# Masking a pair's other row on VectorE instead of with TensorE products, in an attention LSTM with a small mixture of experts

## The chip, the cores and the metric

The kernel runs on one core of one Trainium2 chip. The metric is the device time of one execution in microseconds (us); the time given is the median of several executions. Lower is better.

## The reference

For 64 rows b, an LSTM with attention runs over 128 steps t. H = D = 128, and each row has its own context of 77 vectors.

```python
def attend(h):
    q = h @ Wq.T
    scores = jnp.einsum('bc,bsc->bs', q, context)
    alpha = jax.nn.softmax(scores, axis=-1)
    ctx = jnp.einsum('bs,bsc->bc', alpha, context)
    return jnp.tanh(jnp.concatenate([ctx, h], axis=-1) @ Wout.T + b_out)

def step(carry, x_t):
    h, c, attn = carry
    inp = jnp.concatenate([x_t, attn], axis=-1)
    gates = inp @ W_ih.T + b_ih + h @ W_hh.T + b_hh
    i, f, g, o = jnp.split(gates, 4, axis=-1)
    c = jax.nn.sigmoid(f) * c + jax.nn.sigmoid(i) * jnp.tanh(g)
    h = jax.nn.sigmoid(o) * jnp.tanh(c)
    attn_out = attend(h)
    return (h, c, attn_out), attn_out
```

The input of a step is the layer norm of x. Behind the recurrence stand the residual, a second layer norm, a gate that picks two of eight experts for each row b from the mean over t, and the sum of the experts' gelu outputs with these gates, added to the residual.

## The kernel before

The kernel is written with one instruction stream for each engine and semaphores between them. The order of each stream is fixed by hand, and an engine works through its stream in that order.

*Preparation.* The contexts are multiplied once by Wq (the keys, L697, copied by ScalarE in L401 with a factor 0.5) and by a part of Wout (the values, L703). Keys of two rows b form a pair: the 77 + 77 columns of a pair (`PC` = 154) are one matrix for the score product.

*The recurrence.* The 64 rows are cut into two groups g of 32 (`G` = 2, `NB` = 32). A step does both, interleaved. For each group:

- gates: bias and x products (`x_gates`, L723 and L726) for the next step, the products of the attention output (`attn_gates`, L734), and those of h (`h_uses`, L743, L746), all into one bank; then tanh on ScalarE (L410), the state on VectorE (L534, L537), tanh (L415), h and its transpose on VectorE (L546, L549)
- scores (`scores`, L759): for each of 16 pairs one fp32 product (two instructions each) of h with the keys of the pair, into `ps_row`, where 4 quadrants of 32 partitions hold 8 rows each. Row `32 j + r` is one of the two rows of its pair, but the product fills all 154 columns, so half of them belong to the other row of the pair. They must not count in the softmax.
- the mask: ahead of the scores, `open_scores` (L752) writes -1e30 into the other row's columns by a bf16 product of two constants, `par` and `big`, one for each quadrant, and the scores are added to it
- softmax: VectorE takes the negated maximum of each row from PSUM (`row_max`, L530); ScalarE takes the exponential from PSUM with that as its bias, and its sum (`exps`, L405)
- `transpose_exp` (L767, L770) brings the exponentials into the other layout, VectorE places them (`place_weights`, L542) and takes 1/sum (L553), and the value products follow (`tail_values`, L777, and `values`, L784); VectorE scales them (L558), `transpose_attn` (L792) and a tanh (L419) give the attention output, which the next step's L734 reads

Between the mask and the second group's x products PE also does the transposes for the two layer norms: in even steps x and y (L799, L805), in odd steps z (L814).

VectorE's order within a step is: `c_terms` and `h_out` of both groups, `row_max` of group 0, layer-norm work (L563, L470, L474 in even steps, L578, L480 in odd ones), `row_max` of group 1, then `place_weights` and 1/sum of group 0, those of group 1, and the scaling. PE's order around the change is this:

```python
                if t >= 1:
                    attn_gates(kb, t, 1)
                for g in range(G):
                    open_scores(g)
                ...
                if t + 1 < T:
                    pe.wait_ge(s_tg, kb + 1)
                    x_gates(t + 1, 1)
                scores(ka, 0)
                scores(kb, 1)
                transpose_exp(ka, 0)
                h_uses(0, t == T - 1)
                tail_values(ka, 0)
```

*The experts* come after the recurrence (L887, L451, L452, L654 and a part on GpSimd); nothing of them is touched.

Of the kernel before, what the change touches and what calls it, by code (L numbers as in the profile page):

```python
# [7 lines left out]
ALU = mybir.AluOpType  # L8
ACT = mybir.ActivationFunctionType
AX_X = mybir.AxisListType.X  # L10
F32 = mybir.dt.float32
BF16 = mybir.dt.bfloat16
# [5 lines left out]
G = 2  # L18
NB = B // G
NC = NB // 2  # L20
J = 4
R = NB // J
NP = R // 2
# [4 lines left out]
PC = 2 * S  # L28
# [3 lines left out]
U = 2  # L32
STEPS2 = T // U
TURNS = T * G
BIG = -1e30
FG = 4
FTILES = B // FG
FV = FG - 1
# [5 lines left out]
C_FOLD = C_SEL2 + NB  # L44
C_MASK = C_FOLD + B
C_OWN = C_MASK + 2
C_PAR = C_OWN + 2 * NB
C_BIG = C_PAR + R
C_ONE = C_BIG + PC
C_ALL = C_ONE + NB  # L50

# [6 lines left out]
def constants():  # L58
    c = np.zeros((128, C_ALL), np.float32)
    c[:, C_ID:C_ID + 128] = np.eye(128)  # L60
    for pair in range(NC):
        for half in range(2):
            row = 32 * (pair // NP) + 2 * (pair % NP) + half
            c[row, C_SEL + half * NC + pair] = 1
            c[row, C_SEL2 + 2 * pair + half] = 1
    for r in range(128):
        c[r, C_FOLD + r % B] = 1.0 / T
    c[32:, C_MASK + 0] = -1
    c[64:, C_MASK + 1] = -1
    c[:, C_OWN:C_OWN + NB] = 1  # L70
    for i in range(NP):
        for j in range(J):
            first = C_OWN + NB + R * j + 2 * i
            c[32 * i:32 * i + TC, first:first + 2] = 1
    for parity in range(2):
        c[parity, C_PAR + parity:C_PAR + R:2] = 1
    for col in range(PC):
        half = col // SA if col < 2 * SA else (col - 2 * SA) // SB
        c[1 - half, C_BIG + col] = BIG
    c[[0, 32, 64], C_ONE:C_ONE + NB] = 1  # L80
    return c


def xattn_moe(nc, x_tbd, ctx_dup, w_gates, b_ih, b_hh, w_q, w_out, b_out,
              gate_w, gate_b, expert_w, expert_b, consts, out):
    x_tb = x_tbd.rearrange("t b d -> (t b) d")
    with ExitStack() as ctx:
        def sb(name, shape, dt):
            return ctx.enter_context(nc.sbuf_tensor(name, shape, dt))
# [4 lines left out]
        cst = sb("cst", [128, C_ALL], F32)  # L94
        ident = cst[:, C_ID:C_ID + 128]
        sel = cst[:, C_SEL:C_SEL + NB]
        sel2 = cst[:, C_SEL2:C_SEL2 + NB]
        fold = cst[:, C_FOLD:C_FOLD + B]
        own = cst[:, C_OWN:C_OWN + 2 * NB]

        def mask(n):
# [6 lines left out]
        keys = sb("keys", [128, PAIRS, PC], F32)  # L108
# [13 lines left out]
        bhi = sb("bhi", [128, 4, 128], BF16)  # L122
        b3 = sb("b3", [128, J, 4, 32], BF16)
        ones = sb("ones", [128, NB], BF16)
        par = sb("par", [128, R], BF16)
        big = sb("big", [128, PC], BF16)
        onesf = sb("onesf", [B, 128], F32)
        bo = sb("bo", [128, 1], F32)
        ew = sb("ew", [128, E, 128], F32)
# [10 lines left out]
        hT = [sb(f"hT{g}", [128, PAD + NB], F32) for g in range(G)]  # L140
        neg_max = [sb(f"neg_max{g}", [128, 1], F32) for g in range(G)]
        expo = [sb(f"expo{g}", [128, PC], F32) for g in range(G)]
        den = [sb(f"den{g}", [128, 1], F32) for g in range(G)]
        rden = [sb(f"rden{g}", [128, 1], F32) for g in range(G)]

# [43 lines left out]
        ps_row = [bank[2 + g][:, 0:PC] for g in range(G)]  # L189
# [17 lines left out]
        s_kc = sem("keys_copied")  # L207
# [10 lines left out]
        s_mx = sem("neg_max_ready")  # L218
# [155 lines left out]
        def _(act):  # L374
# [15 lines left out]
            copy_xT(0)  # L390


            for n in range(10):
                act.wait_ge(s_kp, n + 1)
                if n < 8:
                    to, part = keys[:, 4 * n:4 * n + 4, 0:2 * SA], bank[n % 2][:, :]
                    part = part.rearrange("p (q c) -> p q c", q=4)
                else:
                    to = keys[:, 16 * (n - 8):16 * (n - 7), 2 * SA:]
                    part = bank[n % 2][:, 0:NC * TC].rearrange("p (q c) -> p q c", q=16)  # L400
                act.activation(to, part, ACT.Copy, scale=0.5).then_inc(s_kc, 1)  # L401

            def exps(k, g):
                act.wait_ge(s_mx, k + 1)
                act.activation(expo[g][:, :], ps_row[g], ACT.Exp, bias=neg_max[g][:, 0:1],  # L405
                               accum_out=den[g][:, :]).then_inc(s_ex, 1)

            def gates_tanh(k, g):
# [46 lines left out]
        def _(dve):  # L455
# [5 lines left out]

                dve.memset(bank[2 + g][:, :], 0.0).then_inc(s_ms, 1)
            dve.wait_ge(s_kw, 48)
            dve.tensor_copy(par[:, :], cst[:, C_PAR:C_PAR + R])
            dve.tensor_copy(big[:, :], cst[:, C_BIG:C_BIG + PC])
            dve.tensor_copy(ones[:, :], cst[:, C_ONE:C_ONE + NB]).then_inc(s_ms, 1)

            def ln1_stats(n):
# [58 lines left out]

            def row_max(k, g):
                dve.wait_ge(s_sc, k + 1)
                dve.tensor_reduce(neg_max[g][:, :], ps_row[g], AX_X, ALU.max, negate=True).then_inc(s_mx, 1)  # L530

            def c_terms(k, g):
                dve.wait_ge(s_tg, k + 1)
# [144 lines left out]
        def _(pe):  # L678
            mm = pe.matmul
# [5 lines left out]
            for n in range(10):  # L685
                g, c = divmod(4 * n, NC) if n < 8 else (n - 8, 0)
# [13 lines left out]
                for q in range(4):  # L700
# [4 lines left out]
                    else:  # L705
                        for i in range(NP):
                            last = mm(bank[2 + n % 2][32 * i:32 * i + TC, 128 * q:128 * q + 128],
                                      ctx_tails[:, g * NC + NP * q + i, :, :].rearrange("p f s -> p (f s)"), wo[:, :],
                                      start=True, stop=True)
# [5 lines left out]
            def rows_of(j, rows):  # L715
                return slice(32 * j, 32 * j + rows)
# [29 lines left out]
                    mm(ps_atT[g][quadrant(q), :], wh[:, quadrant(q)], of_h, start=is_last, stop=False,  # L746
                       skip_group_check=True)

            def open_scores(g):

                for j in range(J):
                    mm(ps_row[g][rows_of(j, R), :], par[:, :], big[:, :], start=True, stop=False, skip_group_check=True)  # L752

            def scores(k, g):
                pe.wait_ge(s_hT, k + 1)
                for i in (3, 2, 1, 0):
                    for j in range(J):
                        width = 2 * i + 2
                        last = mm(ps_row[g][rows_of(j, width), :], pair_of(hT[g], j * NP + i, i),  # L759
                                  keys[:, g * J * NP + j * NP + i, :], start=False, stop=(i == 0),  # L760
                                  skip_group_check=True)
                last.then_inc(s_sc, 1)

# [59 lines left out]
            for t in range(T):  # L823
                ka, kb = 2 * t, 2 * t + 1
                if t >= 1:
                    attn_gates(ka, t, 0)
                    h_uses(1, False)
                    transpose_attn(kb - 2, 1)
                if t + 1 < T:
                    pe.wait_ge(s_tg, ka + 1)  # L830
                    x_gates(t + 1, 0)
                if t >= 1:
                    attn_gates(kb, t, 1)
                for g in range(G):
                    open_scores(g)
                if t % 2 == 0 and t // 2 + 1 < STEPS2:
                    transpose_x(t // 2 + 1)
                if t % 2 == 0 and t >= 2:
                    transpose_y(t // 2 - 1, t // 2 - 2)
                if t % 2 == 1 and t >= 5:  # L840
                    transpose_z(t // 2 - 2, t // 2)
# [8 lines that stand above are left out]
                values(0, (3, 2))  # L850
                transpose_exp(kb, 1)
                values(0, (1, 0)).then_inc(s_vl, 1)
                tail_values(kb, 1)
                values(1, (3, 2))
                transpose_attn(ka, 0)
                values(1, (1, 0)).then_inc(s_vl, 1)
# [83 lines left out]
```

## Time and profile before

| | us |
|---|---|
| median of 3 runs | 1214.45 |
| their range | 1210.28 to 1215.88 |
| the profiled execution | 1207.23 |
| its span, first to last instruction | 1205.4 |

| engine | busy us | share of the span |
|---|---|---|
| PE (matmul) | 1147.2 | 95% |
| VectorE (DVE) | 677.1 | 56% |
| ScalarE (ACT) | 465.4 | 39% |
| GpSimd (POOL) | 240.1 | 20% |

The recurrence takes the span from about 40 to 1070 us, 8 us a step. In the profile PE is TensorE's matmul side, PEld its weight loads, DVE VectorE, ACT ScalarE and POOL GpSimd. L752 is line 752 of the kernel. "expo<-bank,neg_max" names what an instruction writes and what it reads, with the numbers of buffers left out. The ends of matmuls are modelled, so a busy PE is not PE at its peak. "x8" says how many instructions a line merges, and the time in brackets is how long the engine sat idle ahead of it, with the instruction that ended the wait.

### The profile page before, as it was taken

The numbers are of one execution on the slowest core, as the hardware profiler recorded it, in microseconds if no ns is written. First come the engines' busy times: TensorE is split into PE (matmuls) and PEld (weight loads), VectorE is DVE, ScalarE is ACT, GpSimd is POOL, SyncE is SP. The second block draws the span as 40 slices with busy tenths as digits, with TensorE's granted clock in tenths as the row PEclk, the third lists the DMA queues.
The fourth block names the chain that finished last, engine by engine and source line by source line (L and its number), as shares of the span: only waits on it lengthen the run. The fifth ranks groups of instructions, "written<-read, shape, count | busy, mean of one in ns | idle before, by whom it ended". The sixth has DMA issues, their size and how long they took to land.

```text
span 1205.4 us, 77979 instructions
## 1 busy us (share of the span) xinstructions
PE 1147.2 (95%) x35514; PEld 818.6 (68%) x35514; DVE 677.1 (56%) x2969; ACT 465.4 (39%) x1677; POOL 240.1 (20%) x584
## 2 busy tenths in 40 slices
PE   4999999999999999999999999999999999979998
PEld 2677767777777777777777776777777777744443
DVE  4455555555455555555555555455555555549998
ACT  1333333333333333333333333333333333329887
POOL 1011111111111111111111111111111111109997
PEclk9999999999999999999999999999999999989999
DMA  5000000000000000000000000000000000001222
GB/s 225 8 11 13 13 12 13 13 14 13 11 14 13 11 14 13 13 12 13 13 14 11 13 14 10 13 14 11 14 13 13 14 11 13 9 23 44 71 76 74
DMA packets 25465, 28.27 MB, mean 23 GB/s; under 512 B 3248, under 2 KB 19888, under 8 KB 24624
## 3 DMA queue, kind: packets, MB, share of 16 engines
q1 hardware_dynamic: 24416, 21.85, 5.7%
q8 instruction: 279, 4.57, 1.6%
q10 hardware_dynamic: 720, 1.44, 0.3%
q14 instruction: 50, 0.41, 0.1%
HBM read 19.08 MB, written 4.19 MB: 19 GB/s over the span
## 4 chain that ended last, share of the span: by engine, by line
PE 87%; DVE 6%; ACT 3%; issue 3%; DMA 1%; POOL 0%; SPq 0%; POOLq 0%
PE bank L759 23%; PE bank L784 19%; PE bank L887 9%; PE bank L734 8%; PE bank L777 8%; PE bank L726 4%; PE bank L723 4%; DVE neg_max L530 3%; ACT tg L410 2%; DVE aw L542 2%; PE bank L792 1%; PE bank L752 1%; PE bank L799 1%; PE bank L814 1%; DMA xa<-in_x_tbd 1%
## 5 line engine op out<-in xcount | busy, mean ns | idle before, releaser
L784 PE MATMUL bank<-vals,aw 128*8 128x128 f32 (+3 forms) x8192 | 304.7, 273 | 4.3 <-issue 3.7
L759 PE MATMUL bank<-keys,hT 128*8 128x154 f32 (+3 forms) x8192 | 293.0, 293 | 0.5 <-issue 0.4
L759 PEld LDWEIGHTS bank<-keys,hT 128*8 128x8 f32 (+3 forms) x8192 | 204.4, 88 | 59.8 <-issue 2.1
L784 PEld LDWEIGHTS bank<-vals,aw 128*8 128x8 f32 (+3 forms) x8192 | 204.2, 88 | 13.2 <-issue 10.4
L419 ACT ACTIVATE ctx_attn<-bank,bo 128x32 f32<-128x32 f32 x256 | 73.7, 288 | 281.7 <-PE bank L792 274.3
L405 ACT ACTIVATE expo<-bank,neg_max 128x154 f32<-128x154 f32 x256 | 100.0, 391 | 209.5 <-DVE neg_max L530 209.5
L558 DVE TENSOR_SCALAR vs<-bank,rden 128x128 f32<-128x128 f32 x256 | 89.7, 351 | 122.0 <-PE bank L784 106.9
L542 DVE TENSOR_TENSOR aw<-bank,cst 128x64 f32<-128x64 f32 x256 | 57.4, 224 | 132.5 <-PE bank L770 132.5
L530 DVE TENSOR_REDUCE neg_max<-bank 128x1 f32<-128x154 f32 x256 | 81.5, 318 | 81.4 <-PE bank L759 74.8
L328 POOL TENSOR_SCALAR ve<-mv 128x1 f32<-128x1 f32 x64 | 14.3, 223 | 523.4 <-DVE mv L474 523.4
L734 PE MATMUL bank<-wg,ctx_attn 128*32 128x128 f32 x2032 | 113.4, 284 | 4.1 <-issue 1.1
L777 PE MATMUL bank<-tails,aw 128*8 128x128 f32 x2048 | 104.9, 274 | 10.0 <-DVE aw L542 0.9
L887 PE MATMUL bank<-zT,ew 128*128 128x512 f32 x256 | 113.8, 598 | 0.0
L410 ACT ACTIVATE tg<-bank 128x128 f32<-128x128 f32 x256 | 71.1, 278 | 109.5 <-PE bank L734 108.7
L743 PE MATMUL bank<-wg,hT 128*32 128x128 f32 x2032 | 107.7, 274 | 0.2 <-issue 0.2
L726 PE MATMUL bank<-wg,xT 128*32 128x128 f32 x2048 | 103.2, 273 | 1.1 <-issue 0.9
L546 DVE SCALAR_TENSOR_TENSOR h<-tg,tc 128x32 f32<-128x32 f32 x256 | 49.2, 192 | 77.9 <-ACT tc L415 77.9
L654 DVE SCALAR_TENSOR_TENSOR acc<-bank,tile_gates,acc 128x128 f32<-128x128 f32 x336 | 91.8, 342 | 0.0
L415 ACT ACTIVATE tc<-tg 128x32 f32<-128x32 f32 x256 | 58.6, 229 | 81.5 <-DVE tg L537 81.0
L534 DVE SCALAR_TENSOR_TENSOR terms<-tg 128x64 f32<-128x64 f32 x256 | 57.7, 225 | 57.3 <-ACT tg L410 56.5
L734 PEld LDWEIGHTS bank<-wg,ctx_attn 128*32 128x32 f32 x2032 | 45.3, 108 | 59.6 <-ACT ctx_attn L419 56.4
L887 PEld LDWEIGHTS bank<-zT,ew 128*128 128x128 f32 x256 | 47.7, 192 | 56.0 <-DVE acc L654 27.8
(104 smaller groups left out, 1681.4 us busy)
## 6 DMA issues: line engine op xcount, KB each, us to landing
ctx_attn<-in_ctx_dup SPq DMA_DIRECT2D x4, 1024.0 KB, 12.0
xb<-in_x_tbd SPq DMA_DIRECT2D x64, 64.0 KB, 1.9
xo<-in_x_tbd SPq DMA_DIRECT2D x16, 256.0 KB, 2.7
out<-res SPq DMA_DIRECT2D x16, 256.0 KB, 2.0
xa<-in_x_tbd SPq DMA_DIRECT2D x63, 64.0 KB, 1.8
wf<-in_w_gates ACTq DMA_DIRECT2D x1, 832.0 KB, 11.8
ew<-in_expert_w SPq DMA_DIRECT2D x1, 512.0 KB, 15.0
cst<-in_consts SPq DMA_DIRECT2D x1, 258.0 KB, 4.6
```

Of the source, the lines that this page charges most:

```text
L405: act.activation(expo[g][:, :], ps_row[g], ACT.Exp, bias=neg_max[g][:, 0:1], accum_out=den[g][:, :]).then_inc(s_ex, 1)
L410: act.activation(tg[g][:, 0:4, :].rearrange("p m h -> p (m h)"), ps_gates[g], ACT.Tanh)\
L530: dve.tensor_reduce(neg_max[g][:, :], ps_row[g], AX_X, ALU.max, negate=True).then_inc(s_mx, 1)
L558: dve.tensor_scalar(vs[g][:, :], ps_val[g], rden[g][:, 0:1], None, ALU.mult).then_inc(s_vs, 1)
L654: dve.scalar_tensor_tensor(out=acc[:, n % 2, q:q + 1, :], in0=bank[k % 4][:, q * T:(q + 1) * T].unsqueeze(1), scalar=tile_gates[:, n % 2, ...
L726: last = mm(ps_gates[g][quadrant(q), :], of_x, wg[:, 0, q, :, :], start=False, stop=False, skip_group_check=True)
L734: last = mm(ps_gates[g][quadrant(q), :], of_attn, wg[:, 1, q, :, :], start=False, stop=True, skip_group_check=True)
L743: mm(ps_gates[g][quadrant(q), :], of_h, wg[:, 2, q, :, :], start=False, stop=False, skip_group_check=True)
L759: last = mm(ps_row[g][rows_of(j, width), :], pair_of(hT[g], j * NP + i, i), keys[:, g * J * NP + j * NP + i, :], start=False, stop=(i == 0 ...
L777: mm(ps_val[g][rows_of(j, R), :], aw[g][:, PAD + NB + R * j:PAD + NB + R * (j + 1)], tails[:, g * J + j, :], start=True, stop=False, skip_ ...
L784: last = mm(ps_val[g][rows_of(j, width), :], pair_of(aw[g], j * NP + i, i), vals[:, g * J * NP + j * NP + i, :], start=False, stop=(i == 0 ...
L887: pe.matmul(bank[k % 4][:, :], ew[:, e, :], zT[:, n * FG:(n + 1) * FG, :].rearrange("p b t -> p (b t)"), start=True, stop=True).then_inc(s ...
```

## The change

TensorE's mask products (`open_scores`) go. The first score product of each quadrant now opens its accumulation itself. The keys are stored negated (factor -0.5), so the scores are negated. VectorE's reduction becomes an instruction that adds the mask, +1e30 at the other row's columns, to the scores from PSUM, writes the sum of 128x154 to a new SBUF tile `masked`, and takes the minimum of each row in the same pass; the minimum of the negated scores is the negated maximum. The exponential reads `masked` with the factor -1. The mask is kept in fp32 for all 128 partitions in the constants, and the two bf16 copies of constants ahead of the loop go.

```diff
-BIG = -1e30
+BIG = 1e30
@@
     for col in range(PC):
         half = col // SA if col < 2 * SA else (col - 2 * SA) // SB
-        c[1 - half, C_BIG + col] = BIG
+        for j in range(J):
+            c[32 * j + 1 - half:32 * j + R:2, C_BIG + col] = BIG
@@
+        big = cst[:, C_BIG:C_BIG + PC]
@@
-        par = sb("par", [128, R], BF16)
-        big = sb("big", [128, PC], BF16)
@@
+        masked = [sb(f"masked{g}", [128, PC], F32) for g in range(G)]
@@
-                act.activation(to, part, ACT.Copy, scale=0.5).then_inc(s_kc, 1)
+                act.activation(to, part, ACT.Copy, scale=-0.5).then_inc(s_kc, 1)
 
             def exps(k, g):
                 act.wait_ge(s_mx, k + 1)
-                act.activation(expo[g][:, :], ps_row[g], ACT.Exp, bias=neg_max[g][:, 0:1],
+                act.activation(expo[g][:, :], masked[g][:, :], ACT.Exp, bias=neg_max[g][:, 0:1], scale=-1.0,
                                accum_out=den[g][:, :]).then_inc(s_ex, 1)
@@
-            dve.tensor_copy(par[:, :], cst[:, C_PAR:C_PAR + R])
-            dve.tensor_copy(big[:, :], cst[:, C_BIG:C_BIG + PC])
@@
             def row_max(k, g):
                 dve.wait_ge(s_sc, k + 1)
-                dve.tensor_reduce(neg_max[g][:, :], ps_row[g], AX_X, ALU.max, negate=True).then_inc(s_mx, 1)
+
+                dve.tensor_tensor_reduce(masked[g][:, :], ps_row[g], big, 1.0, 3e38, ALU.add, ALU.min,
+                                         neg_max[g][:, :]).then_inc(s_mx, 1)
@@
-            def open_scores(g):
-
-                for j in range(J):
-                    mm(ps_row[g][rows_of(j, R), :], par[:, :], big[:, :], start=True, stop=False, skip_group_check=True)
-
@@
-                                  keys[:, g * J * NP + j * NP + i, :], start=False, stop=(i == 0),
+                                  keys[:, g * J * NP + j * NP + i, :], start=(i == NP - 1), stop=(i == 0),
                                   skip_group_check=True)
@@
-                for g in range(G):
-                    open_scores(g)
```

## Rows read from the trace of the kernel before

**Rows 1.** The page: busy time, granted clock in 40 slices, chain by line.

```profile
PE 1147.2 (95%) x35514; PEld 818.6 (68%) x35514; DVE 677.1 (56%) x2969; ACT 465.4 (39%) x1677; POOL 240.1 (20%) x584
...
PEclk9999999999999999999999999999999999989999
...
PE bank L759 23%; PE bank L784 19%; PE bank L887 9%; PE bank L734 8%; PE bank L777 8%; PE bank L726 4%; PE bank L723 4%; DVE neg_max L530 3%; ACT tg L410 2%; DVE aw L542 2%; PE bank L792 1%; PE bank L752 1%; PE bank L799 1%; PE bank L814 1%; DMA xa<-in_x_tbd 1%
```

**Rows 2.** Timeline (start us, us), even step, between gate products and x products.

```profile
507.15 0.42 PE L734 MATMUL bank<-wg,ctx_attn 128*32 128x128 f32 x8
...
507.40 0.32 PE L752 MATMUL bank<-big,par 128*8 128x154 bf16 x8
...
507.65 0.28 ACT L410 ACTIVATE tg<-bank 128x128 f32<-128x128 f32 x1 [0.16 <-PE bank L734]
...
507.81 0.27 PE L805 MATMUL bank<-cst,ctx_attn 128*128 128x128 f32 x1
...
508.01 0.24 PE L723 MATMUL bank<-b,ones 128*32 128x128 bf16 x4
```

**Rows 3.** Timeline, the odd step behind it, same place.

```profile
515.71 0.28 ACT L410 ACTIVATE tg<-bank 128x128 f32<-128x128 f32 x1 [0.39 <-PE bank L734]
...
516.04 0.24 PE L723 MATMUL bank<-b,ones 128*32 128x128 bf16 x4
```

**Rows 4.** Waits of the run: us in total, times, longest us.

```profile
PEld bank L723 <- ACT tg L410: 37.8, 211, 0.6
```

**Rows 5.** Timeline, even step, from the scores to the values.

```profile
509.59 0.32 DVE L530 TENSOR_REDUCE neg_max<-bank 128x1 f32<-128x154 f32 x1 [0.45 <-PE bank L759]
...
509.94 0.39 ACT L405 ACTIVATE expo<-bank,neg_max 128x154 f32<-128x154 f32 x1 [1.12 <-DVE neg_max L530]
...
510.23 0.19 ACT L405 ACTIVATION_READ_ACCUMULATOR expo<-bank,neg_max 128x1 f32 x1
510.34 0.18 DVE L474 BATCH_NORM_AGGREGATE mv<-st 128x2 f32<-128x6 f32 x1
...
510.56 0.24 PE L770 MATMUL bank<-cst,expo 128*26 128x32 f32 x8
...
510.64 0.32 DVE L530 TENSOR_REDUCE neg_max<-bank 128x1 f32<-128x154 f32 x1
...
510.88 0.23 DVE L542 TENSOR_TENSOR aw<-bank,cst 128x64 f32<-128x64 f32 x1
...
511.02 0.15 DVE L553 RECIPROCAL rden<-den 128x1 f32<-128x1 f32 x1
...
511.16 0.41 PE L777 MATMUL bank<-tails,aw 128*8 128x128 f32 x8
...
511.71 0.24 PEld L767 LDWEIGHTS bank<-cst,expo 128*32 128x32 f32 x8
...
511.88 0.24 PE L770 MATMUL bank<-cst,expo 128*26 128x32 f32 x8
...
512.20 0.23 DVE L542 TENSOR_TENSOR aw<-bank,cst 128x64 f32<-128x64 f32 x1 [1.03 <-PE bank L770]
```

**Rows 6.** Groups by line and shape: busy us, mean ns | idle us, releasers.

```profile
L405 ACT ACTIVATE expo<-bank,neg_max 128x154 f32<-128x154 f32 x256 | 100.0, 391 | 209.5 <-DVE neg_max L530 209.5
...
L530 DVE TENSOR_REDUCE neg_max<-bank 128x1 f32<-128x154 f32 x256 | 81.5, 318 | 81.4 <-PE bank L759 74.8
L419 ACT ACTIVATE ctx_attn<-bank,bo 128x32 f32<-128x32 f32 x256 | 73.7, 288 | 281.7 <-PE bank L792 274.3
L410 ACT ACTIVATE tg<-bank 128x128 f32<-128x128 f32 x256 | 71.1, 278 | 109.5 <-PE bank L734 108.7 <-PE bank L726 0.9
...
L415 ACT ACTIVATE tc<-tg 128x32 f32<-128x32 f32 x256 | 58.6, 229 | 81.5 <-DVE tg L537 81.0
...
L542 DVE TENSOR_TENSOR aw<-bank,cst 128x64 f32<-128x64 f32 x256 | 57.4, 224 | 132.5 <-PE bank L770 132.5
...
L563 DVE TENSOR_TENSOR y<-bank,xb 128x128 f32<-128x128 f32 x64 | 18.0, 281 | 1.4 <-PE bank L805 1.4
```

More of the change, by code:

```diff
@@ L46 @@
 C_OWN = C_MASK + 2
-C_PAR = C_OWN + 2 * NB
-C_BIG = C_PAR + R
+C_BIG = C_OWN + 2 * NB
 C_ONE = C_BIG + PC
@@ L74, in constants @@
             c[32 * i:32 * i + TC, first:first + 2] = 1
-    for parity in range(2):
-        c[parity, C_PAR + parity:C_PAR + R:2] = 1
     for col in range(PC):
         half = col // SA if col < 2 * SA else (col - 2 * SA) // SB
-        c[1 - half, C_BIG + col] = BIG
+        for j in range(J):
+            c[32 * j + 1 - half:32 * j + R:2, C_BIG + col] = BIG
     c[[0, 32, 64], C_ONE:C_ONE + NB] = 1
```

## The prediction

> **What bounds the kernel now.** I read the page first. PE is busy for 95% of the span, its clock is granted in full through the whole recurrence, and the chain of work that ended last runs mostly through the score products (L759), the value products (L784) and the gate products (L723, L726, L734) [rows 1]. Line L752, the mask products that the change removes, has about 1% of that chain, L530, the reduction that it replaces, 3%. One percent of 1205 us is 12 us and 3% is 36 us, so both sides of the change look as if they were on the path. But a chain that follows PE back from instruction to instruction counts work that PE does while it would have waited anyway. So I read the timeline of one even step for what each wait ends on, and of odd and even steps at other places of the run. What lies ahead of the 128 steps and behind them hardly changes.
>
> Two places count. The first is PE's stretch between the second group's gate products (L734) and the next products for that group (L723). L723 waits until ScalarE's tanh (L410) has read the same bank. The tanh runs from 507.65 to 507.93, L752 from 507.40 to 507.72, two transposes follow it, and L723 begins at 508.01 [rows 2]. In an odd step the tanh ends at 515.99 and L723 begins at 516.04 [rows 3]. Over the run, PE's weight loads waited for that tanh 211 times out of 255 [rows 4]. So here the tanh is what ends last, and L752 stands in its shadow.
>
> The second place is the turn from scores to values [rows 5]. The first group's scores are complete at about 509.55; its reduction (L530) takes 509.59 to 509.91, its exponential (L405) and the readout of the sum end at 510.42, the transposing products (L767, L770) end at 510.80, VectorE places the weights (L542) at 510.88, and PE goes on with L777 at 511.16. PE had nothing left but the h products and waited. VectorE cannot begin L542 before 510.88 for another reason as well: the second group's L530 stands ahead of it in its queue, from 510.64 to 510.96, and the next instruction starts some 0.08 us before the end of the one in front. L770's end plus 0.08 gives 510.88 too (the second group's L542, with an empty queue, starts at 512.20, also 0.08 after its L770 ends at 512.12). The two paths tie, in odd steps as well, and both hold PE.
>
> **The change part by part.**
>
> *The mask products go.* 8 products a step, 1024 in all, with an extent of 0.32 us a step [rows 2]. By the first place the tanh covers them: what starts it, the end of L734, does not depend on them, since they are issued behind it. What is left is the even step's L723: it begins 0.08 us after the tanh's end, where the odd step shows 0.05 [rows 2, 3]. The even step has two transposes in the shadow, and the last still streams at 508.08. With L752 gone they end earlier: 0.03 us x 64 = 1.9 us gained. The bounds are 0 and the chain's share: the 1% is rounded, so at most 1.5% or 18 us, 0.14 us a step, if each L752 were truly paid. I take 1.9, since the tanh wait is shown directly.
>
> *Opening flags, negated keys, the mask kept as fp32.* The score products are the same in number and size. The scale of the ten key copies is an immediate before and after. The exponential gets an immediate scale; L415, the row I price it from, has one too. Two casts ahead of the loop fall away in front of a 5.9 us wait for a weight DMA. All at nothing, ends 0 and 0.2 us.
>
> *VectorE's reduction becomes add, minimum and a write of 128x154.* No row shows this operation. L530, the reduction alone, takes 318 ns [rows 6]. Two-operand additions from PSUM and SBUF into SBUF take 224 ns for 64 columns and 281 for 128 [rows 6]; carried on at (281-224)/64 = 0.89 ns a column, 154 columns cost 304. So the stream itself costs 304 to 318; I take 318, since the operation also folds a row to one value. The minimum must then be delivered as a second, 128x1 result. The nearest rows are on ScalarE, which does this with a separate readout of 0.19 us that ends 0.09 us after its main instruction (509.94 + 0.39 = 510.33 against 510.42), and on VectorE a 128x1 reciprocal (L553) behind L542, which ends 0.06 us after it [rows 5]. Ends: -0.014 us (304, delivery free) and +0.153 (delivery not overlapped, at L553's 0.15). I take x = +0.06, from the row on VectorE.
> The Trainium skill ("VectorE: DVE Perf Modes", Two Vector instructions with no wait between them) says that an operation that also writes out its accumulator is two instructions, the main one and a read. No row of this trace has one on VectorE; by it the free delivery of the lower end would be unlikely, and the sum would stay near the value taken.
>
> *The exponential reads SBUF in place of PSUM.* L405 costs 391 ns for 154 columns and L419 288 for 32, both with a bias pointer: 0.844 ns a column. L410, a tanh from PSUM without one, takes 278 for 128, hence 278 - 96 x 0.844 = 197 for 32. L415, a tanh from SBUF of 32, takes 229 [rows 6]. So y = +0.032 us. Ends 0 and 0.04.
> The Trainium skill ("VectorE: DVE Perf Modes", The TRN2 errata) gives ScalarE 224 cycles plus the columns from SBUF against 172 from PSUM at 1.2 GHz, an estimate of 0.043 us a call; the rows say 0.032. With the page's figure the sum would be 1.4 us higher.
>
> *Where x and y land.* The first group's path takes both: reduction, exponential, transposing products, L542. The second group's reduction delays the same L542 by x alone. The larger counts: x + y = 0.092 us a step, with nothing behind it on PE to hide it, since PE already waits there. 128 x 0.092 = 11.8 us. The second group's own exponential is later by x + y as well. As in the first group, its readout should end 0.51 us after the reduction, at 511.47, and PE asks for it from 511.71 on, behind the first group's values, a moment that moves too [rows 5]: nothing. Queued behind the first L530 in even steps are L563, L470 and L474, which end at 510.52; the second L530 starts at 510.64 when its scores are there. That leaves 0.12 us and the overlap of 0.08: at x = 0.06 free, at x = 0.15 about free.
>
> *The sum.* +11.8 - 1.9 = +9.9 us on the profiled execution, 1207.2 to 1217.1. That execution lies 7.2 us below the median of the three times. Carried to the median: 1214.45 + 9.9 = 1224.3, 0.8% up.
>
> **The rivals.**
>
> *R1, the delivery is exposed.* If the minimum can be read only after the stream has drained, x = 0.153 and the step grows by 0.185: 23.7 - 1.9 = +21.8, 1236. It decides from x about 0.10. For it: a fold over 154 columns is complete only with the last, and no row of VectorE shows how soon after that it can be read. Should the stream also run at less than a column a cycle, it goes beyond this.
>
> *R2, the delivery costs nothing.* One instruction, at 304 ns: x = -0.014, x + y = 0.018, 2.3 - 1.9 = +0.4, 1215. For it: L530 delivers a 128x1 result within its 318 ns. Against it: that result is its only one, and here both are written.
>
> *R3, the other side: PE's time counts in full.* If PE's stretch between L734 and L723 is bound by its own instructions and not by the tanh, each step gains what the chain books for L752, 0.14 us, 18 us in all: with the main case's cost, 11.8 - 18 = -6, 1208. It decides when L752's cost a step exceeds x + y. For it: the chain. Against it: L723's waits [rows 3, 4], and the 0.05 us after the tanh.
>
> *R4, not doing what it says.* The products are plainly gone. The mask could move the cost only if the two-bank operation were slower for its second source, which is R1's size. No own chance.
>
> **How the numbers follow.** Main case 0.50, R1 and beyond 0.20, R2 0.20, R3 0.10. The prediction is the main case, 1224. The range leaves out the far part of R3 and what lies beyond R1: 1210 to 1237. A measurement of this kernel tells a change from none at about 0.5%, 6 us. Slower by more than that are R1 and most of the main case (it falls under 6 us only if x is below 0.03): 0.64. Within 0.5%: R2 and the rest of the main case, 0.27. Faster: R3 without its near part, 0.09.
>
> **What would show it.** On VectorE, the new L530's instruction and, if there is one, its readout: their ends together 0.38 us after the start. On ScalarE, L405 at 423 ns instead of 391. PE's waits for the exponential ahead of L767 and for L542 ahead of L777 longer by some 0.09 us a step together. L723 about 0.05 us after the tanh in even and odd steps, and the time from L734 to L723 otherwise unchanged. The prediction is wrong if L723 moves up by 0.1 us or more (R3), if the new instruction ends within 0.32 us (R2), or if L405 gets no slower.

## The result, and the profile after

The changed kernel takes 1202.32 us in the median of 5 runs (1200.94 to 1206.15), against 1214.45 us before (1210.28 to 1221.31 in 5 runs beside it): ratio 0.9915, 95% interval 0.9889 to 0.9941. The ratio compares all the runs and says 0.9% faster, about 10 us (the two medians alone lie 12 us apart), where 0.8% slower was forecast and the range began at 1210.

The profiled executions show little of this difference. That of before took 1207.23 us, less than any timed run; that of after 1206.15, the slowest of its five. Only their parts can be compared.

The page of the changed kernel, the lines that answer to [rows 1] (its L733, L753, L778, L528 and L404 are L734, L759, L784, L530 and L405 of before):

```profile
PE 1137.7 (94%) x34490; PEld 789.5 (66%) x34490; DVE 684.7 (57%) x3223; ACT 474.0 (39%) x1677; POOL 239.7 (20%) x584
...
PEclk9999999999999999999999999999999999979999
...
PE bank L753 23%; PE bank L778 19%; PE bank L879 9%; PE bank L733 9%; PE bank L771 8%; PE bank L722 5%; PE bank L725 4%; ACT tg L409 4%; DVE masked L528 3%; DVE aw L541 2%; PE bank L793 1%; PE bank L786 1%; PE bank L742 1%; DMA xa<-in_x_tbd 1%; PE bank L761 1%
```

PE has 1024 products and 1024 weight loads fewer. Where the chain had L752 it now has more of the tanh (L409 4% for 2%): the tanh's wait did not go away with the work that had stood in it. PE's weight loads behind it now wait 53.4 us in all where [rows 4] have 37.8:

```profile
PEld bank L722 <- ACT tg L409: 53.4, 217, 0.7
```

The timeline of an even step, same place as [rows 2]:

```profile
505.78 0.43 PE L733 MATMUL bank<-wg,ctx_attn 128*32 128x128 f32 x8
...
506.27 0.28 ACT L409 ACTIVATE tg<-bank 128x128 f32<-128x128 f32 x1 [0.16 <-PE bank L733]
...
506.30 0.27 PE L799 MATMUL bank<-cst,ctx_attn 128*128 128x128 f32 x1
...
506.60 0.24 PE L722 MATMUL bank<-b,ones 128*32 128x128 bf16 x4
```

From the tanh's end to L722 it is now 0.05 us, 0.08 before; from L733's start to L722's 0.82 for 0.86. The second place, which answers to [rows 5]:

```profile
508.18 0.32 DVE L528 CUSTOM_DVE_ANT_0 masked<-bank,cst 128x154 f32<-128x154 f32 x1 [0.42 <-PE bank L753]
508.43 0.08 DVE L528 DVE_READ_ACCUMULATOR2_ANT neg_max<- 128x1 f32 x1
...
508.54 0.42 ACT L404 ACTIVATE expo<-masked,neg_max 128x154 f32<-128x154 f32 x1 [1.09 <-DVE neg_max L528]
...
508.87 0.19 ACT L404 ACTIVATION_READ_ACCUMULATOR expo<-masked,neg_max 128x1 f32 x1
...
509.19 0.24 PE L764 MATMUL bank<-cst,expo 128*26 128x32 f32 x8
...
509.23 0.32 DVE L528 CUSTOM_DVE_ANT_0 masked<-bank,cst 128x154 f32<-128x154 f32 x1
...
509.51 0.23 DVE L541 TENSOR_TENSOR aw<-bank,cst 128x64 f32<-128x64 f32 x1
...
509.79 0.41 PE L771 MATMUL bank<-tails,aw 128*8 128x128 f32 x8
```

The minimum is delivered by a second instruction of 0.08 us, which starts 0.07 us before the end of the main one and so ends with it. From the first reduction to the exponential it is 0.36 us for 0.35; from the second to L541 0.28 for 0.24; from the first reduction to L771 1.61 for 1.57. By shape, as in [rows 6]:

```profile
L404 ACT ACTIVATE expo<-masked,neg_max 128x154 f32<-128x154 f32 x256 | 108.6, 424 | 202.3 <-DVE neg_max L528 202.3
...
L528 DVE CUSTOM_DVE_ANT_0 masked<-bank,cst 128x154 f32<-128x154 f32 x256 | 81.6, 319 | 75.9 <-PE bank L753 69.8
...
L528 DVE DVE_READ_ACCUMULATOR2_ANT neg_max<- 128x1 f32 x256 | 21.2, 83 | 0.0
```

None of this gives 10 us. So I took the length of every step from the timeline (start of the first group's tanh to its next start, 125 steps). The shortest eighth of the steps, odd and even apart, gives a **clean step**; what the loop takes beyond 125 clean steps are the **pauses**.

| profiled execution | clean step, odd / even | the 125 steps as run | pauses |
|---|---|---|---|
| before | 7.79 / 7.83 us | 1007.6 us | 31.3 us |
| after | 7.84 / 7.84 us | 1002.6 us | 22.6 us |

The clean step has become longer, by 0.05 and 0.01 us (4 us in all). The gain is in the pauses, 8.7 us between these two executions. By the medians it must be more: 0.9915 is 10.3 us, and 10.3 + 4 = 14 us. A pause looks like this in the timeline, first before, then after the change:

```profile
748.89 0.27 PE L784 MATMUL bank<-vals,aw 128*2 128x128 f32 x1 [0.71 <-issue]
748.89 0.08 PEld L784 LDWEIGHTS bank<-vals,aw 128*2 128x2 f32 x1 [1.00 <-issue]
```

```profile
513.19 0.11 PEld L733 LDWEIGHTS bank<-wg,ctx_attn 128*32 128x32 f32 x2 [0.62 <-issue]
513.19 0.30 PE L733 MATMUL bank<-wg,ctx_attn 128*32 128x128 f32 x2 [0.35 <-issue]
```

PE stops in the middle of a run of equal products, waits for nothing that the profile shows, and goes on. The page's DMA part has the stream behind it, before and after:

```profile
q8 instruction: 279, 4.57, 1.6%
```

```profile
q8 instruction: 271, 4.44, 1.6%
```

8 packets and 0.13 MB less for 2048 PE instructions: 64 bytes an instruction, 256 to a packet of 16 KB. 2 x 35514 PE instructions are 4.55 MB, so this queue carries PE's own stream. The lines of the loop make 546 PE instructions a step before (34975 products, each with its load, over 128 steps) and 530 after. A clean step of 7.81 us would want 70 a microsecond; the loop as a whole gets 67.8 (546 in 8.06 us). My theory is therefore that **PE's instructions come too slowly for the pace of the step**, and that a shorter stream runs out less often.

The traces show it directly. I counted PE's instructions (weight loads, products, semaphore instructions) from the first in the trace on, over 106 to 122 steps of each loop. A weight load is called late when it starts over 0.15 us later behind the one ahead of it than is usual, by the median, at its place in the step. In the kernels with pauses most late loads stand at one and the same place of each 256 instructions: the first load from count 193 on. In the step they stand all over, in 9 to 13 different lines of the kernel, so what they share is the place in the stream, as if a 16 KB packet ended there. Both pauses shown above stand there, at counts 194 and 193 of their 256.

| kernel | times that PE passed this place | late there | us late there | us late elsewhere |
|---|---|---|---|---|
| before | 251 | 85 | 34.1 | 7.1 |
| changed | 249 | 56 | 24.1 | 5.7 |
| e1_no_mask | 244 | 75 | 32.9 | 6.7 |
| e3_two_products | 253 | 57 | 22.7 | 7.0 |
| e4_tiny_products | 257 | 86 | 32.2 | 8.4 |
| e9_delay | 249 | 59 | 23.9 | 4.0 |
| e10_more_tiny | 251 | 138 | 62.2 | 7.2 |
| e5_h_merged | 241 | 2 | 0.4 | 2.2 |
| e6_merged | 192 | 0 | 0.0 | 3.3 |

The kernels e1 to e10 are those of the next section. The microseconds lie somewhat above the pauses, as a part of a late start can be made up where PE would wait next anyway.

The packets of q8 fit. Exactly one of them lands between two passes of the place. In the kernel before, a late PE goes on 1.40 us after that landing (median; 1.27 to 1.52 in the middle 80%), and in none of the kernels sooner than 1.19 us after it. A packet takes 0.88 to 1.48 us, and where it takes longer, a late PE goes on later by as much (0.98 us for each us, by a straight line through the 85 cases).

Late is the stretch that asks for more than the mean: the 256 instructions ahead of a late load would have taken 3.28 us in the median, those ahead of the others 3.81. From one pass to a late next one it is 3.72 us, in medians 1.1 from the pass to the start of the next packet, 1.1 for the packet and 1.4 from its landing to PE's going on. From this follows an estimate of 69 instructions a microsecond for the supply (256 in 3.72 us). What starts a packet, and why 1.4 us pass behind its landing, no run shows.

The Trainium skill ("Runtime: NRT & Kernel Launch", Instruction fetch mechanics) also has blocks of 16 KiB with 256 instructions, and calls the cost of crossing into the next one mostly hidden. The count agrees with the 256, and not with the hiding: here the pauses are 2 to 3% of the loop.

### The profile page after: what moved, and what is told of

It is laid out like the page before. It is cut to its first block, busy times and chain, and to the rows that moved or that the text cites. A ratio compares the mean times of both kernels' runs of the same rounds, so it can differ in the third digit from the quotient of the medians.

```text
span 1204.4 us, 76185 instructions
## 1 busy us (share of the span) xinstructions
PE 1137.7 (94%) x34490; PEld 789.5 (66%) x34490; DVE 684.7 (57%) x3223; ACT 474.0 (39%) x1677; POOL 239.7 (20%) x584
## 4 chain that ended last, share of the span: by engine, by line
PE 85%; DVE 6%; ACT 4%; issue 3%; DMA 1%; POOL 0%; SPq 0%; POOLq 0%; DVEq 0%
PE bank L753 23%; PE bank L778 19%; PE bank L879 9%; PE bank L733 9%; PE bank L771 8%; PE bank L722 5%; PE bank L725 4%; ACT tg L409 4%; DVE masked L528 3%; DVE aw L541 2%; PE bank L793 1%; PE bank L786 1%; PE bank L742 1%; DMA xa<-in_x_tbd 1%; PE bank L761 1%
## 5 line engine op out<-in xcount | busy, mean ns | idle before, releaser
L778 PE MATMUL bank<-vals,aw 128*2 128x128 f32 (+3 forms) x8192 | 298.7, 273 | 1.4 <-issue 1.4
L753 PE MATMUL bank<-keys,hT 128*8 128x154 f32 (+3 forms) x8192 | 292.0, 294 | 0.0
L753 PEld LDWEIGHTS bank<-keys,hT 128*8 128x8 f32 (+3 forms) x8192 | 202.0, 88 | 60.3 <-DVE hT L548 0.2
L778 PEld LDWEIGHTS bank<-vals,aw 128*8 128x8 f32 (+3 forms) x8192 | 203.2, 88 | 5.8 <-issue 3.6
L404 ACT ACTIVATE expo<-masked,neg_max 128x154 f32<-128x154 f32 x256 | 108.6, 424 | 202.3 <-DVE neg_max L528 202.3
L541 DVE TENSOR_TENSOR aw<-bank,cst 128x64 f32<-128x64 f32 x256 | 57.5, 225 | 134.4 <-PE bank L764 134.2
L528 DVE CUSTOM_DVE_ANT_0 masked<-bank,cst 128x154 f32<-128x154 f32 x256 | 81.6, 319 | 75.9 <-PE bank L753 69.8
L733 PE MATMUL bank<-wg,ctx_attn 128*32 128x128 f32 x2032 | 112.4, 284 | 4.3 <-issue 1.5
L771 PE MATMUL bank<-tails,aw 128*8 128x128 f32 x2048 | 104.9, 274 | 8.8 <-DVE aw L541 0.4
L409 ACT ACTIVATE tg<-bank 128x128 f32<-128x128 f32 x256 | 70.9, 277 | 105.5 <-PE bank L733 104.7
L545 DVE SCALAR_TENSOR_TENSOR h<-tg,tc 128x32 f32<-128x32 f32 x256 | 49.1, 192 | 80.4 <-ACT tc L414 80.4
L733 PEld LDWEIGHTS bank<-wg,ctx_attn 128*32 128x32 f32 x2032 | 43.0, 108 | 60.6 <-ACT ctx_attn L418 57.2
```

Source lines behind the costliest of these rows:

```text
L404: act.activation(expo[g][:, :], masked[g][:, :], ACT.Exp, bias=neg_max[g][:, 0:1], scale=-1.0, accum_out=den[g][:, :]).then_inc(s_ex, 1)
L409: act.activation(tg[g][:, 0:4, :].rearrange("p m h -> p (m h)"), ps_gates[g], ACT.Tanh)\
L528: dve.tensor_tensor_reduce(masked[g][:, :], ps_row[g], big, 1.0, 3e38, ALU.add, ALU.min, neg_max[g][:, :]).then_inc(s_mx, 1)
L733: last = mm(ps_gates[g][quadrant(q), :], of_attn, wg[:, 1, q, :, :], start=False, stop=True, skip_group_check=True)
L771: mm(ps_val[g][rows_of(j, R), :], aw[g][:, PAD + NB + R * j:PAD + NB + R * (j + 1)], tails[:, g * J + j, :], start=True, stop=False, skip_ ...
L778: last = mm(ps_val[g][rows_of(j, width), :], pair_of(aw[g], j * NP + i, i), vals[:, g * J * NP + j * NP + i, :], start=False, stop=(i == 0 ...
```

## The experiments

Each ratio is to the kernel before, run on the same chip; clean step, pauses and PE instructions a microsecond (those of a step over the mean step of the loop) come from the one profiled execution.

| kernel | PE products | clean step, us | pauses, us | instr./us | ratio (95% interval) |
|---|---|---|---|---|---|
| before | 35514 | 7.79 / 7.83 | 31.3 | 67.8 | 1 |
| changed | 34490 | 7.84 / 7.84 | 22.6 | 66.1 | 0.9915 (0.9889 to 0.9941) |
| e1_no_mask | 34490 | 7.79 / 7.79 | 31.7 | 65.9 | 0.9894 (0.9866 to 0.9922) |
| e2_vector_only | 35514 | 7.84 / 7.88 | 31.9 | 67.3 | 1.0013 (0.9992 to 1.0035) |
| e3_two_products | 34746 | 7.79 / 7.80 | 22.7 | 67.0 | 0.9854 (0.9822 to 0.9886) |
| e4_tiny_products | 35514 | 7.84 / 7.84 | 29.4 | 67.7 | 1.0003 (0.9982 to 1.0023) |
| e5_h_merged | 33978 | 8.33 / 8.36 | 1.1 | 62.5 | 1.0294 (1.0260 to 1.0328) |
| e6_merged | 30138 | 9.25 / 9.25 | 0.4 | 50.0 | 1.1249 (1.1212 to 1.1287) |
| e7_after_merged | 29882 | 9.27 / 9.27 | 1.3 | 49.4 | 1.1269 (1.1225 to 1.1313) |
| e8_half_tiny | 35002 | 7.84 / 7.84 | 25.1 | 67.0 | 0.9926 (0.9898 to 0.9954) |
| e9_delay | 35514 | 8.00 / 8.04 | 23.9 | 66.6 | 1.0073 (1.0043 to 1.0103) |
| e10_more_tiny | 36538 | 7.80 / 7.86 | 60.9 | 67.6 | 1.0221 (1.0169 to 1.0273) |
| e11_wide_again | 34746 | 7.79 / 7.79 | 22.8 | 67.0 | 0.9869 (0.9830 to 0.9908) |
| e12_after_again | 34490 | 7.84 / 7.84 | 24.8 | 66.0 | 0.9891 (0.9855 to 0.9926) |

No kernel gets past 68 PE instructions a microsecond. Those that by their clean step would want 67.6 or more have pauses, and those that would want 62.6 or less have next to none; none lies between. The mean is not the whole story: the changed kernel would want 67.6 and still pauses, as its instructions are not spread evenly over the step.

**e1: the products taken out, nothing else.** This kernel leaves the mask out, so its softmax is not that of the reference; the work of the other engines is the same.

```diff
-                                  keys[:, g * J * NP + j * NP + i, :], start=False, stop=(i == 0),
+                                  keys[:, g * J * NP + j * NP + i, :], start=(i == NP - 1), stop=(i == 0),
...
-                for g in range(G):
-                    open_scores(g)
```

> The kernel before without its 8 mask products a step; the scores open their sums themselves, reduction and exponential stay as they were. The mask is left out, so each row's softmax also counts its pair's columns. Supply theory (the gain comes from pauses of PE that the profile books as issue, fewer because PE's stream is 16 instructions a step shorter, products and weight loads counted): clean step 0.03 us shorter in even steps, pauses down by some 9 us, median about 1199 to 1203, ratio 0.987 to 0.991. My prediction's theory (only the tanh's shadow counts): ratio 0.998, about 1212. Theory that VectorE's or ScalarE's new instructions brought the gain: ratio 1.000 to 0.998.

Median 1200.95 us. The whole gain of the change is here, and a bit more. The clean step lost 0.04 us in even steps and nothing else, 2.5 us. The profiled execution, with 31.7 us of pauses, is the slowest of its six (1206.09), so its pauses don't speak for the median. They stand at the place in the stream as the others do (75 late loads there). What the clean step does not explain of 0.9894, some 10 us, I put down to fewer pauses in the other runs; that was not seen directly in this kernel.

**e2: VectorE's part alone.** The changed kernel with the mask products (in bf16, with the new sign) ahead of the scores.

```diff
-                                  keys[:, g * J * NP + j * NP + i, :], start=(i == NP - 1), stop=(i == 0),
+                                  keys[:, g * J * NP + j * NP + i, :], start=False, stop=(i == 0),
...
+                for g in range(G):
+                    open_scores(g)
```

> The changed kernel with the 8 mask products kept ahead of the scores, so VectorE's and ScalarE's part alone. Supply theory: x + y is all that is left, 0.05 us a step or 6 us, and the pauses of before: ratio 1.003 to 1.006, about 1219. My prediction's theory: the same, 1.004. Theory that VectorE's part brought the gain: ratio below 0.995.

1215.40 us. The clean step is 0.05 us longer, odd and even, 6 us in all, but the time only 0.13%, 1.6 us, with zero inside the interval, and less than the 0.3% expected. VectorE's part brings no gain; and its cost does not arrive in full either.

**e3: the same mask with fewer instructions.** `par` becomes 128 columns wide, so one product writes the mask of all four quadrants.

```diff
-                for j in range(J):
-                    mm(ps_row[g][rows_of(j, R), :], par[:, :], big[:, :], start=True, stop=False, skip_group_check=True)
+                mm(ps_row[g], par[:, :], big[:, :], start=True, stop=False, skip_group_check=True)
```

> The kernel before with the mask written by one 128-column product for each group in place of four 8-column ones that run side by side: 4 PE instructions a step for 16 (products and weight loads), and the same columns streamed through the array, two passes of 154. VectorE as before. Supply theory (the number of instructions counts): 12 of 16 gone, pauses down by 6 to 9 us, ratio 0.991 to 0.995. Theory that the array time of the mask counts: ratio 1.000. My prediction's theory: 0.999 to 1.001.

1195.83 us: faster than both kernels, at 18 us below the one before. PE does the mask still:

```profile
507.27 0.11 PEld L751 LDWEIGHTS bank<-big,par 128*128 128x128 bf16 x2 [0.20 <-issue]
507.27 0.31 PE L751 MATMUL bank<-big,par 128*128 128x154 bf16 x2
...
507.40 0.28 ACT L410 ACTIVATE tg<-bank 128x128 f32<-128x128 f32 x1 [0.43 <-PE bank L734]
```

The mask is 0.31 us of PE as before, and it stands in the tanh's shadow as before; what is gone are 12 instructions a step.

The gain is 1.5% where 0.5 to 0.9% was expected, and more than that of e1, which has 16 instructions a step less. So the direction is as the theory has it, and the size is not: the count of instructions alone does not give it.

**e4: the instructions without their array time.** The changed kernel with 8 products of 8x8 at the old place.

```diff
                     attn_gates(kb, t, 1)
+                for j in range(2 * J):
+                    mm(bank[6][rows_of(j % J, R), 256:264], ones[:, 0:8], ones[:, 0:8], start=True, stop=True,
+                       skip_group_check=True)
```

> The changed kernel with 8 extra products of 8x8 columns where the mask products stood, written to unused columns: PE's 16 instructions a step are back, their array time is nearly nothing. Supply theory: the gain is given back, ratio 0.998 to 1.003 of the kernel before. Theory that the array time counts: stays at 0.991. My prediction's theory: no effect of such products in the tanh's shadow, 0.991 as well.

1214.04 us. The clean step is that of the changed kernel to the digit (7.84 / 7.84), and the gain is given back in full. Products with 8 columns in place of 154 cost as much as the mask did, and PE is late at the place in the stream 86 times again, for 56 in the changed kernel. So it was not the mask's time in the array, and nothing on the path that the timeline of a clean step shows.

**e8: half of them** (4 tiny products in place of 8).

> The changed kernel with 4 extra products of 8x8 columns, half of the 16 instructions a step given back. Supply theory in proportion: half of the gain goes, ratio 0.994 to 0.998. Theory of a threshold or of a beat between the step and the blocks in which instructions come: close to 0.991 or close to 1.000. My prediction's theory: 0.991.

1200.81 us, with 12 runs spread from 1195.27 to 1211.58. The ratio of 0.9926 lies below the 0.994 to 0.998 expected and near the changed kernel's. The middle between that kernel and e4 would be 0.9959 (0.9947 with the changed kernel's second figure, e12), at the edge of the interval: proportion is neither shown nor excluded.

**e10: more of them.** The kernel before with the same 8 tiny products behind its own.

> The kernel before with 8 products of 8x8 columns more behind its 8 mask products: 16 PE instructions a step more. Rate theory: pauses up by 10 to 20 us, ratio 1.008 to 1.018. Theory of a fixed cost for every block (3% more blocks): 1.000 to 1.002, and theory of a beat: either side.

1242.13 us, 2.2% slower, in four runs (0.8 to 1.8% was expected). The clean step has grown by 0.02 us (2.5 us); the pauses have doubled, to 60.9 us. 16 instructions a step less give 1%, 16 more cost 2%: not in proportion, but steeper the fuller the stream. With 562 instructions in a mean step of 8.32 us it runs at 67.6 a microsecond, the same as before, and PE is late at 138 of 251 passes, for 85 before: here the supply sets the pace. A fixed cost for each block fetched would have given 3% more pauses, about 1 us.

**e9: the same stream, a slower step.** A second reduction ahead of the second group's.

```diff
                 dve.wait_ge(s_sc, k + 1)
+                if g == 1:
+                    dve.tensor_reduce(junk[:, :], ps_row[g], AX_X, ALU.max, negate=True)
```

> The kernel before with a second copy of the reduction ahead of the second group's reduction: PE's stream unchanged to the instruction, 0.24 us a step more on VectorE's way to the placed weights, for which PE waits, 31 us in all. Rate theory (PE pauses because its instructions come too slowly for the pace of the step; a slower step lets them catch up): clean step 8.03 to 8.07, pauses fall from 31 to 38 us to under 10, ratio 1.000 to 1.008. Theory of a fixed cost for every block of instructions fetched: pauses stay, ratio 1.022 to 1.027.

```profile
503.06 0.32 DVE L532 TENSOR_REDUCE junk<-bank 128x1 f32<-128x154 f32 x1
503.29 0.31 DVE L533 TENSOR_REDUCE neg_max<-bank 128x1 f32<-128x154 f32 x1
503.52 0.21 DVE L545 TENSOR_TENSOR aw<-bank,cst 128x64 f32<-128x64 f32 x1
```

The clean step is 0.21 us longer (L545 0.46 us behind the first reduction where [rows 5] have 0.24, and the rest a little shorter), which is 26 us in the loop. The time grows by 0.73%, 9 us. By the medians two thirds of the delay are not paid: while PE waits, its instructions arrive. (The two profiled executions lie 20 us apart, 1226.85 and 1207.23, but that of before was a quick one, 8.6 us under the kernel's median of 1215.85 on this chip.) A fixed cost for each block, which would have given 2.2 to 2.7%, is refuted by this too, though the pauses fell less than I had expected, to 23.9 us and not under 10.

**e5 to e7: fewer instructions elsewhere.** Four 32-column products that share their moving operand made one of 128 columns: in e5 that of h for the attention output,

```diff
-                for q in range(J):
-                    mm(ps_atT[g][quadrant(q), :], wh[:, quadrant(q)], of_h, start=is_last, stop=False,
-                       skip_group_check=True)
+                mm(ps_atT[g], wh[:, :], of_h, start=is_last, stop=False, skip_group_check=True)
```

in e6, on top of e3, those of L767 and L792 as well, and in e7 the same three in the changed kernel.

> The kernel before, mask products kept, with the four 32-column products of h for the attention output (L746) made one 128-column product: 24 PE instructions a step fewer, at another place, ahead of PE's wait for the placed weights, so the clean step should stay at 7.79 and 7.83 us. Supply theory (the length of PE's stream counts, wherever it is cut): pauses down by 10 to 25 us, ratio 0.980 to 0.992. Theory that only instructions between L734 and L723 matter: ratio 0.999 to 1.001.

> The kernel before with the two wide mask products and with the same merge at three more places: h for the attention output (L746), the transposing products of the exponential (L767) and of the scaled values (L792). 84 PE instructions a step fewer. Supply theory: most of the pauses go, from about 35 us to under 15, and with 0.00 to 0.05 us a step of the clean step either way the ratio is 0.968 to 0.983. Theory that a fixed cost stands at each reload of PE's instructions, in proportion to their number (15% fewer): pauses down by 5 us more than the mask's part, ratio 0.981 to 0.986. Place theory: as the two wide mask products alone, 0.985.

> The changed kernel with the three merges, 72 PE instructions a step fewer than it. Same vector part as the changed kernel, so about 0.05 us a step (6 us, 0.005) behind the merged kernel with mask products, whose stream is 4 instructions a step longer. All theories that leave the vector part its 0.05 us: that. Should VectorE's route be the better one once pauses are gone: ratio below that kernel's.

All three are much slower, 1245.56, 1361.09 and 1363.65 us, a clear miss, since the clean step did not stay. In e5 it is 0.53 us longer. First the place in the kernel before, then in e5:

```profile
510.62 0.41 PE L743 MATMUL bank<-wg,hT 128*32 128x128 f32 x8
...
510.84 0.24 PE L746 MATMUL bank<-hT,wh 128*32 128x32 f32 x8
```

```profile
504.14 0.40 PE L743 MATMUL bank<-wg,hT 128*32 128x128 f32 x8
...
504.48 0.30 PEld L745 LDWEIGHTS bank<-hT,wh 128*128 128x128 f32 x2 [0.20 <-issue]
504.48 0.41 PE L745 MATMUL bank<-hT,wh 128*128 128x32 f32 x2
504.82 0.12 PEld L775 LDWEIGHTS bank<-tails,aw 128*8 128x8 f32 x8
```

The wide product's weight load comes 0.20 us after the last of the quadrants' and waits for nothing that the profile shows, and the next quadrant product starts 0.34 us after it. At this place the eight small products had cost PE almost nothing: by the profile they end at 511.08, 0.05 us behind their neighbours of L743, and the weights for L777 were not placed before 511.11 [rows 5]. In e3 the same 0.20 us stand ahead of the wide mask product and cost nothing, since they fall in the tanh's shadow. How the 0.53 us divide between this place, which each step has twice, and others I did not work out.
The Trainium skill ("TensorEngine Tiling (Array Packing)", Key Properties) says that a change of the tiling mode drains TensorE; the 0.20 us agree with that, and no run here separates a drain from another reason.
But these runs show what becomes of the pauses: with the step at 8.3 us and 24 instructions fewer they are 1.1 us, and 0.4 and 1.3 us at 9.3. PE is late at the place in the stream twice in e5 and never in e6: once it is slower than its supply, there are next to no pauses. These three changed both the length of the stream and that of the step; e9 and e10 change one each. VectorE's route is 2.6 us behind in e7 against e6 (1363.39 to 1365.06 against 1360.34 to 1362.06), where 6 us was expected; that fits its 0.02 us of clean step there.

**e11 and e12: which is better**, the two wide products or the change, on one chip.

> The kernel with two wide mask products once more, beside the changed kernel on one chip. If its lead is real: 0.984 to 0.988 of before and 0.3 to 0.7% ahead of the changed kernel, of which 0.05 us a step, 6 us or 0.5%, is the shorter clean step.

> The changed kernel once more, beside the one with two wide mask products. All theories: 0.989 to 0.994.

1200.84 and 1203.93 us. Both leads over the kernel before are confirmed. Between the two, the wide products are ahead by 0.2% here, less than the 0.3% to 0.7% expected, and by 0.6% in e3 against the first result, which were taken on different chips; their clean step is 0.05 us shorter, the pauses are alike (22.8 and 24.8 us). The order is likely, and this pair alone does not prove it.

## Why the prediction was wrong

- **What bounds the kernel: half right.** The two places, the tanh's shadow and the tie of the two paths ahead of the weights, stand in the timeline after as before. But I took a clean step for the whole. The pauses were in the profile: the mean step of the loop is 8.06 us, and the even step that I read takes 7.83. I did not compare the two. The rows themselves held one: from the tanh of [rows 2] to that of [rows 3], 507.65 to 515.71, it is 8.06 us.
- **The mask products go: the failed step.** "The tanh covers them" is right for their time in the array, and the 0.03 us of the even step came (0.04 in e1). What failed is that I priced 16 instructions at their time in the array and at nothing else: 1.9 us for them in the sum. Taken away alone they are worth 1.06%, 13 us (e1); put back as tiny ones they cost all of it (e4). The sum lacked a term of about 14 us, the pauses in which PE waits for the next 256 instructions of its stream.
- **VectorE's operation: right kind, size missed.** Priced at 318 ns for the stream, it took 319. The delivery was to end 0.06 us behind, and ends with the main instruction; what it costs is 0.04 to 0.05 us in VectorE's queue ahead of the placed weights, and 0.01 us on the way to the exponential. The two instructions of the Trainium skill ("VectorE: DVE Perf Modes", Two Vector instructions with no wait between them) are there, but the second is nearly free for whoever waits for its result: 0.36 us from the reduction's start to the exponential, for 0.35.
- **The exponential from SBUF: right.** +0.032 us forecast, 424 for 391 ns measured. The estimate of 0.043 us from the Trainium skill ("VectorE: DVE Perf Modes", The TRN2 errata) was a bit high.
- **Where x and y land.** The larger of two paths counts, as I wrote. With the sizes measured these are 0.01 + 0.033 = 0.04 for the first and 0.05 for the second, so 0.05 us a step and not 0.092.
- **No cover behind it: wrong.** "With nothing behind it on PE to hide it" misses the supply: 6 us more of clean steps became 1.6 us in e2, and 26 us became 9 in e9.
- **The rivals.** R3 had the right sign for a wrong reason. It wanted L723 to move up by 0.14 us; it moved by 0.03 to 0.04. R1 did not happen; R2 was near in VectorE's price. None of them had a resource that the products use besides the array.

What stays open: why e1, which has as short a stream as the changed kernel, has no fewer pauses in its profile (late at 75 passes, for 57 in e3) and is not faster than e3 with 4 instructions a step more; by instruction count alone it should be. Its clean step is as short as e3's. Where in the step the end of a block falls may decide; I did not test that. How deep PE's supply is, and what makes a packet start when it does, no run shows.

## What to carry to other kernels

Compare step by step before you trust one timeline of a long unrolled loop: the shortest step times the number of steps, set against the loop's length, tells whether something outside the step's own chain takes time. If so, look whether the pauses share a place in PE's stream, counted by 256 instructions. Where PE would do 68 small instructions or more a microsecond, its instruction stream is a resource (at 62.6 or less it was none here, and nothing was measured between): each product costs there even where it stands in another engine's shadow, and a delay elsewhere costs less than it says. Cut the number of PE instructions first where PE waits anyway, as with one wide product for four narrow ones in a shadow; in a run of overlapping quadrant products the same merge is dear.

## What the runs showed of the hardware that I had not expected

- PE's pauses stand at one place of each 256 instructions of its stream (85 of 251 passes before, 138 of 251 in e10, none of 192 in e6), and a late PE goes on 1.40 us after a packet of its instruction queue has landed.
- PE got no more than 68 instructions a microsecond over the loop: 31 us of pauses in 1008 before, 61 us with 16 instructions more a step (e10), 1 us where the step asked for 62.5 a microsecond (e5).
- Around one fp32 full-array product among quadrant products (e5), PE's weight loads stood idle for 0.20 us ahead of it, and the next quadrant product came 0.34 us behind its start.
- On VectorE the readout of a folded value takes 83 ns and is over when the main instruction ends; on ScalarE it still ends 0.10 us after it (508.96 and 509.06).
